# Two banks of a transposed score pair handled one by one, and the second row pair placed in front of the second transposed pair

### What does this kernel compute?

```python
attn_logits = jnp.einsum('bghnd,bmhd->bghnm', q, k)
causal = jnp.tril(jnp.ones((n, n), dtype=bool))
attn_logits = jnp.where(causal[None, None, None, :, :], attn_logits, NEG_INF)
attn = jax.nn.softmax(attn_logits, axis=-1)
out = jnp.einsum('bghnm,bmhd->bghnd', attn, v)
...
scores = jnp.einsum('bqhd,bkhd->bhqk', q, k) * scale      # second block, no mask
probs = jax.nn.softmax(scores, axis=-1)
out = jnp.einsum('bhqk,bkhd->bqhd', probs, v).reshape(B, T, d)
```

### Which lines change?

The pieces `("T", t, g)` become `("T", t, g, hp)`, one for each of the pair's two banks. TensorE waits for the first bank, makes its product, then waits for the second. Each product (on the diagonal each last mask matmul) raises the semaphore for ScalarE. Where the two banks are not neighbours, ScalarE, which then has two instructions, waits for each bank and gives it back by itself; where they are, one instruction reads both and gives both back. The second row pair is issued in front of the second transposed pair, and the model of the banks follows both changes, so the assignment of banks is made anew.

```diff
+    def transposed(self, t, g, making, reading):
+        side_by_side = list(self.best_run(2))
+        any_two = sorted(range(POOL_BANKS), key=lambda k: (self.free[k], k))[:2]
+        at = [max(self.clock["PE"], max(self.free[k] for k in of) + HANDOVER) for of in (side_by_side, any_two)]
+        apart = at[1] + APART < at[0]
+        of = any_two if apart else side_by_side
+        for hp in range(2):
+            self.take(("T", t, g, hp), "scalar", [of[hp]])
+        self.clock["PE"] = at[apart] + making
+        if apart:
+            for k in of:
+                self.read("scalar", [k], (reading + APART) / 2)
+        else:
+            self.read("scalar", of, reading)
...
-    if -1 <= t_ < LAST - 1:
-        banks.product(("T", t_ + 1, 0), "scalar", 2, 0.16 * width_of(t_ + 1) / CH, 0.2 + 0.73 * width_of(t_ + 1) / CH)
     if -LEAD <= t_ < LAST - LEAD:
         u_, s_ = AT[t_ + LEAD]
         for r_ in range(2, 4):
             width_ = ROWSOF[ORDER[u_][0]][4 * s_ + r_][2] / CH
             banks.product(("row", u_, 4 * s_ + r_), "vector", 1, 0.08 * width_, 0.1 + 0.53 * width_)
+    if -1 <= t_ < LAST - 1:
+        banks.transposed(t_ + 1, 0, 0.16 * width_of(t_ + 1) / CH, 0.2 + 0.73 * width_of(t_ + 1) / CH)
...
-                of = new_banks(("T", t, g))
                 diagonal = a == 0 and kt // 4 == c
                 q, k = QB[u % QRING], KB[u % QRING]
+                of = []
                 for hp in range(2):
                     rows = slice(32 * (2 * g + hp), 32 * (2 * g + hp) + ROWS + MROWS)
+                    of += new_banks(("T", t, g, hp))
                     ins = nc.tensor.matmul(PS[:, of[hp], o:CH], k[rows, kt * P:(kt + 1) * P],
                                            q[rows, c * CH + o:(c + 1) * CH],
                                            start=True, stop=not diagonal)
+                    if not diagonal:
+                        ins.then_inc(scalar_ready, 1)
                 if diagonal:
                     for part in (lower, upper):
                         for hp in range(2):
                             rows = slice(64 * hp, 64 * hp + 64)
                             ins = nc.tensor.matmul(PS[:, of[hp], o:o + P], part[rows, 0, :],
                                                    part[rows, 1, :], start=False, stop=part is upper)
-                ins.then_inc(scalar_ready, 1)
+                            if part is upper:
+                                ins.then_inc(scalar_ready, 1)
...
                 if filled(t):
                     add_zeros()
+                if rows:
+                    row_pair(t, 2)
                 if -1 <= t < LAST - 1:
                     scores(t + 1, 0)
-                if rows:
-                    row_pair(t, 2)
                 if 1 <= t <= LAST:
                     values(t - 1)
...
-                ready(("T", t, g))
-                lo, hi = HOME[("T", t, g)]
+                (lo,), (hi,) = (HOME[("T", t, g, hp)] for hp in range(2))
                 to = PR[t % PRING]
                 if hi == lo + 1:
-                    A.activation(to[:, 2 * g:2 * g + 2, o:CH], PS[:, lo:hi + 1, o:CH], ACT.Exp).then_inc(scalar_taken, 1)
+                    act.wait_ge(scalar_ready, scalar_no[("T", t, g, 1)] + 1)
+                    A.activation(to[:, 2 * g:2 * g + 2, o:CH], PS[:, lo:hi + 1, o:CH], ACT.Exp).then_inc(scalar_taken, 2)
                 else:
-                    A.activation(to[:, 2 * g, o:CH], PS[:, lo, o:CH], ACT.Exp)
-                    A.activation(to[:, 2 * g + 1, o:CH], PS[:, hi, o:CH], ACT.Exp).then_inc(scalar_taken, 1)
+                    for hp, k in enumerate((lo, hi)):
+                        act.wait_ge(scalar_ready, scalar_no[("T", t, g, hp)] + 1)
+                        A.activation(to[:, 2 * g + hp, o:CH], PS[:, k, o:CH], ACT.Exp).then_inc(scalar_taken, 1)
```

More of the change, by code:

```diff
@@ L227, in __init__, with take @@
         self.clock = {"PE": 0.0, "scalar": 0.0, "vector": 0.0}
-    def product(self, piece, reader, count, making, reading):
+    def take(self, piece, reader, of):
         no = scalar_no if reader == "scalar" else vector_no
         no[piece] = len(no)
-        runs = [range(k, k + count) for k in range(POOL_BANKS - count + 1)]
[L233 to L246, removed]
@@ new lines, in take, with read, best_run @@
+        HELD[piece] = [self.holder[k] for k in of if self.holder[k] is not None]
+        HOME[piece] = list(of)
+        for k in of:
+            self.holder[k] = (reader, no[piece])
+    def read(self, reader, of, reading):
+        self.clock[reader] = max(self.clock[reader], self.clock["PE"] + HANDOVER) + reading
+        for k in of:
+            self.free[k] = self.clock[reader]
+    def best_run(self, count):
+        runs = [range(k, k + count) for k in range(POOL_BANKS - count + 1)]
+        return min(runs, key=lambda run: (max(self.free[k] for k in run), sum(self.free[k] for k in run)))
@@ new lines, in product @@
+    def product(self, piece, reader, count, making, reading):
+        of = self.best_run(count)
+        self.clock["PE"] = max([self.clock["PE"]] + [self.free[k] + HANDOVER for k in of]) + making
+        self.take(piece, reader, of)
+        self.read(reader, of, reading)
+    def transposed(self, t, g, making, reading):
[8 more added lines that the diff above has]
+        if apart:
+            for k in of:
+                self.read("scalar", [k], (reading + APART) / 2)
+        else:
+            self.read("scalar", of, reading)
@@ L283 @@
     if -1 <= t_ < LAST - 1:
-        banks.product(("T", t_ + 1, 1), "scalar", 2, 0.16 * width_of(t_ + 1) / CH, 0.2 + 0.73 * width_of(t_ + 1) / CH)
+        banks.transposed(t_ + 1, 1, 0.16 * width_of(t_ + 1) / CH, 0.2 + 0.73 * width_of(t_ + 1) / CH)
     for piece_ in side(t_):
@@ L570, in values @@
                     wait(pe, vector_taken, vector_no[("prep", j, "v", 1)] + 1)
-                wait(pe, scalar_taken, scalar_no[("T", t, 0)] + 1)
+                wait(pe, scalar_taken, scalar_no[("T", t, 0, 1)] + 1)
                 if kt == 0 and t:
```

### Where does the old version spend its time?

The page is one execution under the profiler, slowest core; times in us unless marked ns, Lnnn a source line. Parts: engine busy times, 40 slices in busy tenths (PEclk is TensorE's granted clock), DMA queues, the critical chain, the costliest instruction groups (busy, mean ns, idle before and its releaser), DMA issues. The chain is left out here.

```text
span 1565.5 us, 29045 instructions
## 1 busy us (share of the span) xinstructions
PE 1431.8 (91%) x10488; PEld 521.8 (33%) x10488; DVE 1151.1 (74%) x2727; ACT 1069.1 (68%) x1650; POOL 445.7 (28%) x941
## 2 busy tenths in 40 slices
PE   3799999999999999998999989999999998998494
PEld 2232233323222222332433333433333332444263
DVE  3878788778899989899976757799888898500200
ACT  2166666766678887776898655678888876886163
POOL 5410005202410000332421431155232052133538
PEclk8589999999999999999999897999999999999598
DMA  4410010101010001101010100010100100001000
GB/s 132 120 55 17 19 44 17 57 17 33 16 57 16 16 17 31 36 25 30 14 57 20 35 15 16 6 37 15 57 4 23 30 14 13 4 3 27 7 1 14
DMA packets 49246, 45.58 MB, mean 29 GB/s; under 512 B 19216, under 2 KB 33488, under 8 KB 49104
## 3 DMA queue, kind: packets, MB, share of 16 engines
q1 hardware_dynamic: 46272, 42.34, 10.3%
q10 hardware_dynamic: 2832, 1.40, 0.3%
HBM read 23.38 MB, written 20.19 MB: 28 GB/s over the span
## 5 line engine op out<-in xcount | busy, mean ns | idle before, releaser
L742 DVE TENSOR_REDUCE mx<-PS 128x1 f32<-128x512 f32 x1280 | 808.2, 684 | 107.6 <-PE PS L536 101.0
L937 ACT ACTIVATE PR<-PS 128x1024 f32<-128x1024 f32 (+3 forms) x679 | 625.8, 932 | 233.1 <-PE PS L552 117.0
L576 PE MATMUL PS<-PR,vsb 128*32 128x512 f32 (+3 forms) x3584 | 449.2, 574 | 0.0
L536 PE MATMUL PS<-K,Q 24*128 24x512 f16 (+3 forms) x1792 | 405.9, 375 | 24.8 <-DMA K<-k_st 11.1
L552 PE MATMUL PS<-Q,K 27*128 27x512 f16 (+3 forms) x1792 | 333.8, 369 | 28.5 <-DVE mx L742 12.4
L739 DVE CUSTOM_DVE_ANT_0 masked<-PS,causal 128x384 bf16<-128x384 f32 (+3 forms) x512 | 227.5, 487 | 78.8 <-PE PS L536 77.0
L536 PEld LDWEIGHTS PS<-K,Q 24*128 24x128 f16 x1792 | 106.2, 91 | 425.0 <-issue 155.3
L939 ACT ACTIVATE PR<-PS 128x512 f32<-128x512 f32 (+3 forms) x217 | 121.6, 561 | 82.7 <-PE PS L552 48.2
L1122 POOL TENSOR_TENSOR acc<-acc,ys 128x256 f32<-128x256 f32 x128 | 92.4, 731 | 282.2 <-ACT ys L1014 236.2
L552 PEld LDWEIGHTS PS<-Q,K 27*128 27x128 f16 x1792 | 86.7, 91 | 250.3 <-issue 101.5
L668 PE MATMUL PS<-xTm,w 128*128 128x512 f32 x256 | 146.1, 655 | 0.4 <-DVE mx L742 0.2
(11 more groups left out here) (124 smaller groups left out, 992.5 us busy)
## 6 DMA issues: line engine op xcount, KB each, us to landing
q_st<-part SPq DMA_DIRECT2D x24, 256.0 KB, 3.0
Q<-q_st SPq DMA_DIRECT2D x128, 48.0 KB
K<-k_st SPq DMA_DIRECT2D x124, 48.0 KB
k_st<-part SPq DMA_DIRECT2D x21, 256.0 KB, 3.8
o_st<-OS SPq DMA_DIRECT2D x256, 18.0 KB
oT<-o_st SPq DMA_DIRECT2D x8, 512.0 KB, 4.5
X<-in_L_attn_x_dram SPq DMA_DIRECT2D x4, 512.0 KB, 8.3
Q<-m_st SPq DMA_DIRECT2D x128, 6.0 KB
```

The source lines that it names most:

```text
L536: nc.tensor.matmul(bank[:, 0:width], q[rows, qt * P:(qt + 1) * P], k[rows, half * CH:half * CH + width], start=True, stop=True).then_inc(v ...
L576: ins = nc.tensor.matmul(PS[32 * h:32 * h + 32, AC, o:CH], vsb[j % VRING][:, kt, 9 * head:9 * head + 32], PR[t % PRING][:, h, o:CH], start ...
L742: V.tensor_reduce(top, bank[:, 0:width], AX.X, ALU.max, negate=True).then_inc(vector_taken, 1)
L937: A.activation(to[:, 2 * g:2 * g + 2, o:CH], PS[:, lo:hi + 1, o:CH], ACT.Exp).then_inc(scalar_taken, 1)
```

### How fast was the old version?

| what | value |
|---|---|
| median of three runs | 1567.43 us |
| profiled execution, own time / span | 1567.3 us / 1565.5 us |
| PE busy | 1431.8 us (91%) |
| DVE busy | 1151.1 us (74%) |
| ACT busy | 1069.1 us (68%) |
| PE busy in 100 to 300 us | 195.27 us, DVE 159.34, ACT 133.07 |
| PE busy in 600 to 900 us | 286.36 us, DVE 254.64, ACT 226.18 |
| PE busy in 900 to 1200 us | 287.12 us, DVE 245.73, ACT 224.22 |

### What did the forecast say?

The prediction took TensorE to bound the attention: 26 us from diagonal overlap plus 2 or 3 us from bank handling, less a quarter for VectorE, left about 21 us, giving 1546 us, between 1530 and 1566.

### Did it help?

The kernel now needs 3.3% less time.

The changed kernel takes 1519.55 us (median of 4 runs, 1518.05 to 1521.07) against 1570.24 us for the kernel before in the same comparison: a ratio of 0.9666, with a 95% interval of 0.9617 to 0.9715. The profiled execution of after took 1520.63 us with a span of 1518.8 us; against the span of before, 1565.5 us, that is 46.7 us.

What follows compares the result with a forecast made beforehand.

Steps and rivals of the forecast that it cites:

- TensorE bounds the attention: Between 300 and 600 us TensorE is busy 291.77 of 300 us; only shortening its sequence or few us of waits helps.
- On diagonal steps both pairs run side by side: Second half of 128 diagonal steps: row pair in front overlaps the transposed pair, 0.20 us a step, 26 us in all.
- Handling the banks one by one: Waiting bank by bank, and earlier return of banks that lie apart, may add 2 or 3 us of gain.
- On most steps the new order changes nothing there: Off the diagonal, row and transposed pairs use different row groups and run side by side whichever comes first: no gain.
- A quarter off because VectorE holds banks: VectorE, only 27.56 us idle in 300, sometimes holds banks a faster TensorE needs: a quarter off, about 21 us left.
- The strongest way to the other side: Second transposed pair behind row products, plus new banks: 0.1 us in 448 steps, 45 us, about 1586 us; slower chance 0.09.

### Why was the prediction right or wrong?

Predicted were 1546 us, between 1530 and 1566; measured were 1519.55 us, against 1570.24 for the kernel before. The main cause of the gain is the second row pair in front of the second transposed pair, in two parts: on diagonal steps it overlaps the two pairs (23.4 us of the 46.7 between the two profiled spans), and off the diagonal it pays only because the banks of a pair are handled one by one (19.3 us; without that handling the same order and the same assignment of banks took 1590.23 us). The prediction had the first part and not the second. Below, the second half of a step is the time from its second row or transposed pair to its values product, and steps are compared at full clock; counts out of 299 are of all second halves off the diagonal that have a row pair, at either clock.

- **TensorE bounds the attention, and only its own sequence or its few us of waits can move the end: half right.** Its busy time between 300 and 600 us is 292.19 us after, 291.77 before, and the gain came from its sequence. But its waits were not a few us. A busy time counts a half in which one product runs and the next waits for a bank; off the diagonal the last products of the second halves came 88.9 us late in all before, 82.6 after.
- **On diagonal steps both pairs run side by side, 0.20 us a step, 26 us in all: right, the size in part by luck.** The diagonal steps became 23.4 us shorter. With the row pair moved in front on the diagonal steps alone, and nothing else changed, the kernel took 1540.99 us, 2.2% less than the kernel before it was timed with, and each diagonal step at full clock took 0.18 us less. Of that only 0.14 us are the overlap's own half, and 0.03 us came in the first half of the step, where nothing had been counted.
- **Handling the banks one by one is worth 2 or 3 us: wrong, and this is the term that failed.** In the program as changed, the order needs it. Making each pair together and giving it back together, with the order and the assignment of banks of the changed kernel kept, took 1590.23 us, 70.7 us more than the changed kernel's 1519.55. TensorE's wait for both banks before the first product cost 23.0 us by itself, ScalarE's return of both banks after the second exponential 34.7 us. In fairer terms, with an assignment of banks made for it, the order without the one-by-one handling took 1549.12 us, a ratio to before of 0.9831 against 0.9666 for both: some 26 of 1570.24 us for the handling on top of the order. Without the order it gave 0.4%, 1568.57 us.
- **"On most steps the new order changes nothing there": wrong, because both pairs are not ready together.** The prediction read one diagonal step with everything ready and took it for all. In 213 of 262 compared steps off the diagonal, the second row product of the kernel before came late, and the second half took 0.61 us on average (159.2 us / 262) where ready pairs take 0.32. A step that waits there for a bank can get shorter without less work. Moving the row pair in front turned that wait into one of the transposed pair, and by itself cost 9.8 us in these 262 steps: in 239 of 299 such halves the first transposed product was late, and with it the whole pair. With one-by-one handling it is late in 106; in the other 193 it leaves with the row pair, ScalarE can start on it earlier and give its bank back earlier: 12.8 us less than before in the 262 steps. One by one under the old order saved 7.1 us there. The two parts of the change act together.
- **A quarter off because VectorE holds banks: VectorE does hold them, but no more than before.** In the second halves off the diagonal, products waited for banks under VectorE's maxima in 142 of 299 halves before (58.3 us) and in 109 after (50.5 us). VectorE's busy time between 300 and 600 us rose from 272.44 to 279.25 us; there was room for the faster sequence.
- **The strongest way to the other side, transposed pairs waiting behind row products, 0.1 us a step: not what happened.** With the order alone, the second row product was over 0.1 us late in 13 of 299 halves only; the transposed pair waited for its own banks. The cost was 9.8 us in 262 steps, 0.04 us a step.

Why the order needs the early return more than the old order does can be seen in the assignment of banks: the second transposed pair takes a bank of the same step's first transposed pair in 238 of 448 steps after, and in 27 before. A bank then goes from TensorE to ScalarE and back within one step, so each tenth of a us of its stay can show. The traces bear this out: with the pairs made and given back together under that assignment, products of the second halves off the diagonal waited for the same step's first transposed pair in 151 of 299 halves (82.3 us), in the changed kernel in 79 (30.4 us). That is most of the 70.7 us between the two kernels. Of the 12.8 us, 3.6 lie in the first halves of the steps (582.8 to 579.2 us), which no run assigned to one wait.

The Trainium skill, "TensorEngine Tiling (Array Packing)", section "PSUM Bottleneck", says that once packed tiles speed up TensorE, emptying PSUM may become the limit. The traces agree: ready pairs of both kinds take 0.32 us, and 213 of 262 halves lasted longer because a bank was not back.

### What carries over to other kernels?

A full engine in a busy-time table can still be waiting inside its groups: look for rows of the profile that hold several matmuls side by side and last longer than one of them (0.69 us instead of 0.39), and count how often, before deciding that an order changes nothing. When a pool of banks is scarce, the grain at which banks are waited for and given back is a cost of its own, and it can decide whether a better order pays. Test the parts of such a change together and apart: here they gave 1.7% and 0.4% by themselves and 3.3% jointly.

### What did the runs show of the hardware?

Two row and two transposed products that are ready run side by side: such a half takes 0.32 us, where one matmul's own row is 0.39 us long. A product that waited for its bank started 0.05 us after the reader's return of it in 234 of the 235 late halves before; with the pairs made together, all 198 late ones started within 0.15 us of it.

What was not expected is the clock's share. Stretches granted at half clock inside the attention lasted 81.4 us before and 64.9 us after, and the 37 steps that met one in either trace carry 8.1 us of the gain. The same stretches lasted 112.0 us in the trace with the one-by-one handling alone and 58.0 us in the one with the order on diagonal steps. Whether a smoother sequence keeps the clock up or the difference falls out by chance was not tried.
